# A transformer block with routed experts: cheaper norm sums, a new order in the attention output, router logits by token, and the last residual on GpSimd

### What is the reference?

```python
def _L0_attn_ref(x, w_q, w_k, w_v, w_o, b_o):
    q = (x @ w_q.T).reshape(B, S, H, hd).transpose(0, 2, 1, 3)   # k and v in the same way
    scores = jnp.einsum('bhqd,bhkd->bhqk', q, k) / jnp.sqrt(jnp.float32(hd))
    mask = prefix_lm_mask(NUM_PATCHES, S)                        # causal, first 196 keys open to each other
    attn = jax.nn.softmax(jnp.where(mask == 0, -jnp.inf, scores), axis=-1)
    ctx = jnp.einsum('bhqk,bhkd->bhqd', attn, v).transpose(0, 2, 1, 3).reshape(B, S, D)
    return ctx @ w_o.T + b_o

def _L0_ffn_ref(x, gate_w, gate_b, w1, b1, w3, b3, w2, b2, sw1, sb1, sw3, sb3, sw2, sb2):
    scores = jax.nn.softmax(xt @ gate_w.T, axis=-1)
    idx = jax.lax.top_k(scores + gate_b, 2)[1]
    weights = jnp.take_along_axis(scores, idx, axis=-1)
    # each expert, and the shared one for all tokens:
    #   swiglu((xt @ w1.T + b1) * (xt @ w3.T + b3)) @ w2.T + b2
    return routed + shared            # routed: the two experts' results by weight

x = x + _layernorm(_L0_attn_ref(_layernorm(x), ...))
x = x + _layernorm(_L0_ffn_ref(_layernorm(x), ...))
```

### What was edited?

In the preparation one mask of 128x32 replaces four. In the projection the four norm products go each to a strip of 32 partitions of its own, and stand between the two halves of the next chunk's product in place of behind the values of their own. The rows of ones that attention needs are filled from a smaller tile and stored during the stage before, and the first guard rows are loaded by ScalarE's queue. The attention output gets an unrolled order in which each step works on up to five chunks; the router takes the normed tokens unsplit, one product by token block, and its results stay in PSUM, so the transposes at the head of the routing are left out. In the experts the tails are read two chunks ahead (four buffers in place of three), and `x1` of six chunks is loaded during the first six routed chunks. In the last stage GpSimd adds the residual and SyncE issues the stores.

```diff
-                for m in range(4):
-                    at = m * (P // HD)
-                    own = heads_of[:, m, at:at + P // HD]
-                    nc.gpsimd.memset(own, 1.0).then_inc(iz, 1)
-                    pool.wait_ge(iz, 3 + 3 * m)
-                    nc.gpsimd.affine_select(out=own, in_=own, compare_op=ALU.is_ge, fill=0.0, base=0,
-                                            pattern=[[-HD, P // HD]], channel_multiplier=1).then_inc(iz, 1)
-                    pool.wait_ge(iz, 4 + 3 * m)
-                    nc.gpsimd.affine_select(out=own, in_=own, compare_op=ALU.is_ge, fill=0.0, base=HD - 1,
-                                            pattern=[[HD, P // HD]], channel_multiplier=-1).then_inc(iz, 1)
-                pool.wait_ge(iz, 2 + 3 * 4)
+                own = heads_of[:, 0:P // HD]
+                nc.gpsimd.memset(own, 1.0).then_inc(iz, 1)
+                pool.wait_ge(iz, 3)
+                nc.gpsimd.affine_select(out=own, in_=own, compare_op=ALU.is_ge, fill=0.0, base=0,
+                                        pattern=[[-HD, P // HD]], channel_multiplier=1).then_inc(iz, 1)
+                pool.wait_ge(iz, 4)
+                nc.gpsimd.affine_select(out=own, in_=own, compare_op=ALU.is_ge, fill=0.0, base=HD - 1,
+                                        pattern=[[HD, P // HD]], channel_multiplier=-1).then_inc(iz, 1)
+                pool.wait_ge(iz, 5)
...
+                def norm_sums(n, s):
+                    pe.wait_ge(squared[s], n * 2 + 2)
+                    for m in range(4):
+                        strip = slice(m * STRIP_W, (m + 1) * STRIP_W)
+                        last = nc.tensor.matmul(psT[strip, 0, :], heads_of[:], square[:, m], start=True, stop=True,
+                                                skip_group_check=True)
+                    last.then_inc(summed[s], 1)
+
                 def step(n, s, nxt, prv):
                     if prv is None:
                         turn(0, 0)
                     pe.wait_ge(lo_done[s], n + 1)
                     for side in range(2):
+                        if side == 1 and prv is not None:
+                            norm_sums(*prv)
...
-                    if nxt is not None:
-                        pe.wait_ge(lo_done[nxt[1]], nxt[0] + 1)
-                    else:
-                        pe.wait_ge(bounded[prv[1]], prv[0] + 1)
-                    pe.wait_ge(squared[s], n * 2 + 2)
-                    for m in range(4):
-                        last = nc.tensor.matmul(psT[0:2 * H, 0, :], heads_of[:, m], square[:, m],
-                                                start=(m == 0), stop=(m == 3))
-                    last.then_inc(summed[s], 1)
+                    if nxt is None:
+                        norm_sums(n, s)
...
-                    V.tensor_reduce(norms[:, bass.ds(n * 2 + s, 1)], psT[0:2 * H, 0, :], AX_X, ALU.max)\
+                    V.tensor_reduce(norms[:, bass.ds(n * 2 + s, 1)], psT[:, 0, :], AX_X, ALU.max)\
...
-        ones = ph.sb("ones", [GUARD, HALVES, SEQ])
+        ones = ph.sb("ones", [GUARD, CH])
...
         def load_ones(sp):
             sp.wait_ge(ones_made, 1)
             for s in range(2):
                 for h in range(2):
                     to = h * STRIP + SROWS
-                    sp.dma_start(ks[s][to:to + GUARD].bitcast(F32), ones[:]).then_inc(ones_set, 16)
+                    sp.dma_start(ks[s][to:to + GUARD].bitcast(F32).rearrange("r g (c t) -> r (g c) t", t=CH),
+                                 bcast(ones[:], 1, [GUARD, HALVES * BCH, CH])).then_inc(ones_set, 16)
+
+        def load_queries(sp):
+            load_parts(sp, 0, slice(0, 1), first[0], 0)
+            load_values(sp, 0, slice(0, 1), first[0])
+            load_ones(sp)
+
+        def load_keys(act):
+            load_parts(act, 0, slice(0, 1), first[0], 1)
...
-                load_ones(sp)
-                load_guard(0)
...
             @block.scalar
             def _(act):
+                load_guard(act, 0)
...
+        PROJECT, NORM, ADD, TURN_BACK, LOGITS = 1, 2, 3, 4, 5
+        STEPS = NCH + LOGITS
+
+        def chunk(c):
+            return 0 <= c < NCH
...
+                def store(c):
+                    sp.wait_ge(x1_done, c + 1)
+                    sp.dma_start(x1_scr[c], x1[c % 2][:]).then_inc(x1_stored[c % 2], 16)
+                    sp.wait_ge(x_normed, (c + 1) * TPC)
+                    sp.dma_start(tok_ch[c], xn[c % 2][:]).then_inc(xn_stored[c % 2], 16)
+
+                load_context(0)
+                for k in range(STEPS):
+                    if chunk(k + 1):
+                        load_context(k + 1)
+                    if chunk(k - ADD + 2):
+                        load_x(k - ADD + 2)
+                    if chunk(k - ADD):
+                        store(k - ADD)
...
+                def turn_back(c):
+                    pe.wait_ge(x_normed, (c + 1) * TPC)
+                    if c:
+                        pe.wait_ge(n_kept, c)
+                    transposes(nc, psN, xn[c % 2], ident).then_inc(n_turned, 1)
+
+                def router(c):
+                    pe.wait_ge(n_kept, c + 1)
+                    for j in range(TPC):
+                        for m in range(KT):
+                            last = nc.tensor.matmul(logits[:, c * TPC + j], nt[c % 2][:, m, j * P:(j + 1) * P],
+                                                    gw[:, m], start=(m == 0), stop=(m == KT - 1))
+                    last.then_inc(g_done, 1)
+
+                for k in range(STEPS):
+                    if chunk(k - PROJECT):
+                        projection(k - PROJECT)
+                    if chunk(k):
+                        turn(k)
+                    if chunk(k - TURN_BACK):
+                        turn_back(k - TURN_BACK)
+                    if chunk(k - LOGITS):
+                        router(k - LOGITS)
...
+                for k in range(STEPS):
+                    if chunk(k - NORM):
+                        first_norm(k - NORM)
+                    if chunk(k):
+                        context_hi(k)
+                    if chunk(k - TURN_BACK):
+                        keep_normed(k - TURN_BACK)
+                    if chunk(k - ADD):
+                        second_norm(k - ADD)
...
-                def normed_lo(n, s):
-                    dve.wait_ge(n_hi[s], n + 1)
-                    V.tensor_tensor(nt[s][1][:], psN[:], nt[s][0][:].bitcast(F32), ALU.subtract)\
...
+                for k in range(STEPS):
+                    if chunk(k - ADD):
+                        residual(k - ADD)
+                    if chunk(k - PROJECT):
+                        add_bias(k - PROJECT)
+                    if chunk(k):
+                        context_lo(k)
...
-                for t in range(NT):
-                    last = nc.tensor.transpose(psl[:, t], logits[:, t * P:(t + 1) * P], ident[0:E, 0:E])
-                last.then_inc(by_token, 1)
...
-        TAILS = 3
+        TAILS = 4
...
+                read_tails(NCH + 1)
                 for c in range(NCH, NEC):
-                    if c + 1 < NEC:
-                        read_tails(c + 1)
+                    if c + 2 < NEC:
+                        read_tails(c + 2)
                     add(c)
...
+                        if c - NCH < EARLY:
+                            sp.dma_start(x1_early[:, c - NCH], x1_scr[c - NCH]).then_inc(x1_early_loaded, 16)
...
-        x1 = [ph.sb(f"x1_{i}", [P, TPC, D]) for i in range(IN)]
+        later = [ph.sb(f"x1_{i}", [P, TPC, D]) for i in range(IN)]
+        x1 = [x1_early[:, c] if c < EARLY else later[c % IN][:] for c in range(NCH)]
...
+        def store(eng, c):
+            eng.wait_ge(done, c + 1)
+            eng.dma_start(out_ch[c], res[c % OUT][:]).then_inc(stored[c % OUT], 16)
+
         with nc.Block() as block:
             @block.sync
             def _(sp):
@@ -1782,17 +1756,27 @@
                     if c >= IN:
                         sp.wait_ge(normed, (c - IN + 1) * TPC)
                     sp.dma_start(acc[c % IN][:], sum_ch[c]).then_inc(loaded[c % IN], 16)
-                    if c >= IN:
-                        sp.wait_ge(done, c - IN + 1)
-                    sp.dma_start(x1[c % IN][:], x1_scr[c]).then_inc(x1_loaded[c % IN], 16)
+                    if c >= EARLY:
+                        if c >= EARLY + IN:
+                            sp.wait_ge(done, c - IN + 1)
+                        sp.dma_start(x1[c], x1_scr[c]).then_inc(x1_loaded[c % IN], 16)
+                    if c >= 2:
+                        store(sp, c - 2)
+                for c in range(NCH - 2, NCH):
+                    store(sp, c)
+                for i in range(OUT):
+                    sp.wait_ge(stored[i], NCH // OUT * 16)
 
             @block.gpsimd
             def _(pool):
+                pool.wait_ge(x1_early_loaded, EARLY * 16)
                 for c in range(NCH):
-                    pool.wait_ge(done, c + 1)
```

(173 more changed lines are left out.)

119 lines of the change are left out of this document (21 added, 98 removed).

### What did one profiled run look like?

How to read it: one execution, slowest core, us unless ns; L and a number is a source line. 1 busy time by engine, 2 the same in 40 slices (tenths; PEclk the granted TensorE clock), 3 DMA queues, 4 the chain that set the end, 5 groups by cost and what they waited for, 6 DMA issues and landing times. The chain is left out here.

```text
span 2499.7 us, 37800 instructions
## 1 busy us (share of the span) xinstructions
PE 2164.5 (87%) x14101; PEld 1305.1 (52%) x14101; DVE 1323.4 (53%) x2087; ACT 1789.6 (72%) x2267; POOL 679.0 (27%) x709
## 2 busy tenths in 40 slices
PE   5995999999999999999957738999989999999930
PEld 4872333333333333333335527888877777777720
DVE  4663222222222222222228856988877787778848
ACT  4664999999999999999936625555556555556524
POOL 1111000000000000000003317873356555555531
PEclk9997999999999999999979968999999999999965
DMA  5876655555555555544016618896565665666548
GB/s 186 292 279 166 111 91 89 90 90 90 90 95 95 95 95 94 95 70 69 10 63 206 223 57 298 292 290 224 144 154 136 157 158 131 153 156 161 129 114 314
DMA packets 204202, 365.72 MB, mean 146 GB/s; under 512 B 18680, under 2 KB 141176, under 8 KB 195192
## 3 DMA queue, kind: packets, MB, share of 16 engines
q1 hardware_dynamic: 161040, 299.45, 44.6%
q0 software_dynamic: 34256, 55.20, 11.8%
q10 hardware_dynamic: 8736, 8.78, 1.1%
HBM read 219.81 MB, written 143.42 MB: 145 GB/s over the span
## 5 line engine op out<-in xcount | busy, mean ns | idle before, releaser
L956 ACT ACTIVATE att_prob<-att_scores 128x1024 f32<-128x1024 f32 (+2 forms) x1152 | 1022.7, 1052 | 44.0 <-PE att_scores L908 36.7
L927 PE MATMUL att_out<-att_prob,att_va 128*32 128x512 f32 (+3 forms) x5120 | 592.4, 544 | 14.7 <-DVE att_prob L988 14.7
L908 PE MATMUL att_scores<-att_qs,att_ks 50*128 50x512 f32 (+3 forms) x2560 | 471.3, 434 | 22.0 <-DMA att_qs<-guard 20.5
L908 PEld LDWEIGHTS att_scores<-att_qs,att_ks 50*128 50x128 f32 x2560 | 213.7, 185 | 505.5 <-ACT att_prob L956 429.5
L988 DVE SCALAR_TENSOR_TENSOR att_prob<-att_prob,att_tri 128x512 f32<-128x512 f32 x224 | 144.8, 689 | 614.0 <-ACT att_prob L956 614.0
L1525 POOL DMA_INDIRECT sums<-moe_y,moe_token x156 | 321.9, 2064 | 326.2 <-ACT moe_y L1680 290.5
L1587 PE MATMUL moe_ps<-moe_xt_hi,moe_w_hi 128*128 128x512 f32 x880 | 357.4, 406 | 0.6 <-DVE moe_u L1725 0.6
L1587 PE MATMUL moe_ps<-moe_xt_hi,moe_w_lo 128*128 128x512 f32 x880 | 354.0, 402 | 0.0
L1587 PE MATMUL moe_ps<-moe_xt_lo,moe_w_hi 128*128 128x512 f32 x880 | 352.2, 400 | 0.0
L851 POOL DMA_DIRECT2D ctx_scr<-att_cout x64 | 48.2, 753 | 1002.6 <-DVE att_cout L1006 962.1
L1653 ACT ACTIVATE moe_h<-moe_ps,moe_wb 128x512 f32<-128x512 f32 x220 | 149.0, 678 | 152.3 <-PE moe_ps L1587 145.6
(11 more groups left out here) (203 smaller groups left out, 3077.6 us busy)
## 6 DMA issues: line engine op xcount, KB each, us to landing
moe_wraw<-w_experts SPq DMA_DIRECT2D x55, 1412.0 KB, 7.7
qk_parts<-proj_qk SPq DMA_DIRECT2D x64, 512.0 KB, 4.0
att_qs<-qk_parts SPq DMA_DIRECT2D x180, 128.0 KB
att_ks<-qk_parts SPq DMA_DIRECT2D x180, 128.0 KB
rows_in<-att_zeros SPq DMA_DIRECT2D x13, 1548.0 KB, 20.4
moe_xin<-rows_in SPq DMA_DIRECT2D x39, 516.0 KB, 4.4
proj_xin<-x SPq DMA_DIRECT2D x16, 512.0 KB, 3.9
v_scr<-proj_va SPq DMA_DIRECT2D x16, 512.0 KB, 3.3
```

What stands on the lines that cost most here:

```text
L908: last = nc.tensor.matmul(pss[e % SBUFS][:, h, at:at + CH - q0], ks[s][rows, half, kt * P:(kt + 1) * P], qs[s][rows, half, c * CH + q0:(c ...
L927: last = nc.tensor.matmul(pso[k % 2][strip, q0:], va[team % 2][:, kt, strip], prob[u % PBUFS][:, h, at:at + CH - q0], start=(kt == 0), sto ...
L956: nc.scalar.activation(prob[u % PBUFS][:, half * 2:half * 2 + 2, start:], pss[e % SBUFS][:, :, start:], ACT.Exp, scale=HD ** -0.5)\
```

### How fast was the old version?

| what | value |
|---|---|
| median of three runs | 2495.66 us (2494.31 to 2499.34) |
| profiled execution, its own time | 2501.52 us |
| its span in the trace | 2499.7 us |
| TensorE busy | 2164.5 us, 87% |
| ScalarE busy | 1789.6 us, 72% |
| VectorE busy | 1323.4 us, 53% |
| GpSimd busy | 679.0 us, 27% |
| mean granted TensorE clock | 0.943 |

### Faster or slower?

New time over old: 0.9634, so faster.

The changed kernel takes 2405.05 us (median of four runs, 2404.59 to 2405.32) against 2496.16 us before (2494.31 to 2499.34): a ratio of 0.9634, 95% interval 0.9617 to 0.965, or 91 us less. The profiled execution of after has a span of 2403.4 us, that of before 2499.7 us; that one took 2501.5 us, 5 us more than the median, so the traces show a little more gain than the times.

The account below looks back on a forecast made before the run. TensorE was taken to bound the routed chunks and projection, VectorE the attention output. Terms 42 + 22 + 6 + 9 + 3 + 2 - 2 = 82 us saved gave 2414 us, 8 in 10 between 2388 and 2448.

Parts of the forecast that it names:

- biggest piece: Routed chunks of the experts: tails read one chunk earlier let the row load go sooner, saving 42 of TensorE's 48.8 us wait.
- The last stage: Last stage: stores ahead of later loads in SyncE's order set a round of about 4.3 to 4.5 us; 2 us lost.
- GpSimd's add: Last stage: the residual add on GpSimd was estimated at 1.2 to 2.7 us, from its fill for each of three operands.
- The attention output and the routing: Attention output: one split less a chunk and fewer mutual waits, 22 us; router's transposes ahead of the route removed, 6 us.
- the transposes ahead of the routing: Before the route: the router's 64 transposes go, where VectorE waited 9.2 us; 6 us saved.
- The projection: Projection, bound by TensorE: four norm products go to separate strips and leave the chunk's end, 0.6 us by 16, about 9.
- The head of attention: Head of attention: TensorE waits 20.5 us for guard and ones rows; the ones are stored earlier, saving 3 us.
- the preparation: Start of the kernel: fewer constants, saving 2 us.

### Why was the prediction right, and where it was not?

The prediction was 2414 us with a range of 2388 to 2448, and the kernel takes 2405 against 2496 before. Its biggest piece was the right one. Two of its terms were far off, in opposite directions, and largely cancelled, so that it came within 9 us is in part luck.

**The main cause: the tails of the routed chunks are read one chunk earlier.** Before, GpSimd copied the tails of chunk c + 1 out of the row buffer only behind the four scatter-adds of chunk c - 1, and SyncE could not load new rows into that buffer until then; TensorE, which bounds the experts, waited for them 48.8 us in 18 waits. With this one thing put back in the changed kernel the time was 2475.5 us against 2405.1; as the only change to the kernel before it gave 2424.9 against 2491.8. So it is worth 67 to 70 of the 91 us.

**Its size was 42 us in the sum, and the experts gained 76 in the traces.** The step that failed is that only TensorE's wait for the rows was counted, and less than all of it. From the first transpose of the first routed chunk to that of the last, 38 chunks with the same 3041 products, TensorE's busy time and the granted clock are, in the kernel before and in the changed one:

```profile
1730.70:2359.80 629.10, 579.74 (x3041) 491.80 (x3039) 499.68 (x535) 370.29 (x526) 323.58 (x213) 0.97 0.60 149
1685.60:2241.10 555.50, 555.50 (x3041) 478.44 (x3040) 496.01 (x532) 364.39 (x522) 337.65 (x212) 1.00 0.70 175
```

So 49 us of idle time are gone, and the same products take 24 us less. The second part was missing from the prediction. About 20 us of it are the granted clock, 0.97 against 1.00 (0.03 of 629 us); what the other 4 us are is open. In the kernel before the clock falls behind 13 of the 18 waits for the rows, here behind one of 2.31 us that ends at 1925.43 us, seen in its windows of 4 us:

```profile
1920.00:1924.00 4.00, 3.12 (x16) 2.28 (x14) 3.41 (x5) 2.33 (x7) 0.98 (x3) 1.00 0.70 129
1924.00:1928.00 4.00, 2.57 (x12) 2.29 (x13) 3.36 (x4) 1.95 (x4) 2.52 (x2) 0.79 1.04 407
1928.00:1932.00 4.00, 4.00 (x15) 3.18 (x15) 1.33 (x3) 2.50 (x2) 3.39 (x3) 0.78 0.57 66
1932.00:1936.00 4.00, 4.00 (x20) 3.27 (x19) 3.97 (x4) 2.08 (x3) 3.91 (x3) 1.00 0.29 33
```

A share of 0.79 is a mix of the two levels, 2.4 and 1.2 GHz; the two windows together give away 1.7 us. After a wait of 2.33 us that ends at 1893.40 the windows from 1896 to 1924 show 1.00, so not each wait brings it about. With the tails read early these 38 chunks have 1.00 throughout.

**The last stage was to lose 2 us, and it lost 24.** The prediction did see that each store now stands ahead of a later load in SyncE's order, and took 4.3 to 4.5 us a chunk for the round of add, store, load, statistics and normalisation. The round takes some 12 us, so that figure holds only if three chunks share it, and this is the step that failed: two do. ScalarE takes the root of chunk c + 1 before it normalises chunk c, so the normalisation of c waits for the load of c + 1 too, which stands behind the store of c - 2: an add every 5.85 us against 4.03 before. With the normalisation put first the kernel took 2394.4 us (5.35 us an add), with the stores issued by GpSimd in place of SyncE 2388.6 (4.66 us), with stores and adds both back 2379.4 (3.95 us). With the adds back on VectorE and the stores left with SyncE it took 2432.2 us (7.86 us), since VectorE works in order and the round then held for each chunk. So the order of stores and loads is the main cost, and once the stores are out of SyncE's order, the add on GpSimd in place of VectorE costs about 9 us more (2388.6 against 2379.4).

**GpSimd's add was given 1.2 to 2.7 us and takes 2.34; that it stops VectorE was missed.** The Trainium skill, GPSIMD Engine Reference, 3.1 Elementwise, has a two-input float32 add of 2048 elements at 1.96 times VectorE's time; the rows here have 2342 against 1226 ns, 1.91 times. That small operations of VectorE are held until the add ends is shown with ScalarE's normalisation put first, by a 128x4 product that takes 1979 ns on the mean in place of 162. The Trainium skill, SBUF — State Buffer, Who interferes with whom, states the rule, that an operation of VectorE with two SBUF inputs contends with a GpSimd instruction that reads SBUF and that the one that comes second is blocked for the whole of the other; by that rule the product waits for the end of the add, and the trace agrees (both end at 2345.4 us). In the changed kernel as it stands the adds mostly run while no such operation of VectorE is due, so the hold costs little there: its variance takes 314 ns on the mean against 170, 2.3 us in all, and its products of 128x4 keep their 162 ns:

```profile
L1819 DVE TENSOR_SCALAR comb_var<-comb_mv 128x4 f32<-128x4 f32 x16 | 5.0, 314 | 0.6
```

**The attention output and the routing were to gain 28 us and gained 34.** VectorE bounds both versions (73.49 us busy of 80 after, 95.56 of 110 before), without one of its 1.2 us splits a chunk and with fewer mutual waits. The prediction took some 10.4 us a chunk before; from one residual add to the next it was 9.1 us on the mean (1309.1 to 1445.2 us, 15 intervals), and 7.5 after (1292.5 to 1404.3), which is 24 of the 34 us. The full-precision router products, 35.9 us of TensorE in all, fit beside it. No run parts the new order from the router products, so how the gain is shared between them stays open. That the transposes ahead of the routing were worth 6 us was not tested alone either, and VectorE's wait there did not get shorter: it is 14.4 us against 9.2, now for the end of the router products, while from the last residual add to the routing's first reduction it takes 17.5 us against 21.1.

**The projection was to gain 9 us and gained 5.** The norm products shrank as thought (16.4 to 6.4 us in all, 0.62 us a chunk), but a chunk got only 0.30 us shorter, from 10.72 to 10.42 us (the loads of x, 96.5 us for nine chunks before and 93.8 after). TensorE now waits at the start of a chunk for ScalarE's squares, 4.2 us in 12 waits between 40 and 185 us; before, its norm products waited for them 2.7 us in 12 waits. That is 1.5 of the 4 us that are missing; what the others are is open. The head of attention (3 us predicted, 3.3 found) and the preparation (2 and 2.2) came out as summed.

### What carries over to other kernels?

Look at what frees the buffer of a late load, not at the load: a copy of a few bytes that stood behind long transfers in GpSimd's order cost a stage bound by TensorE some 70 us, about a quarter of it through the clock. Before a store is moved into a queue that also issues loads, follow the round through every engine that works in order: store, next load, statistics, normalisation, result; the number of chunks that share that round sets the period. An add moved from VectorE to GpSimd to unload VectorE may still stop VectorE while it runs.

### What did the runs show of the hardware that was not expected?

- A wait of TensorE of 2.3 us in a stretch that is otherwise busy can be followed by a stretch at the lower clock (0.79 and 0.78 in two windows of 4 us, 1.7 us given away), and another wait as long is not; in the kernel before it was so behind 13 of 18 waits of 2.3 to 4.1 us.
- While GpSimd adds two tiles of 128x1024 (2.34 us), VectorE's product of 128x4 from SBUF takes 1979 ns on the mean in place of 162 with the normalisation put first, and its operation of 128x4 with one tile and constants 1351 ns on the mean in place of 170 with the stores issued by GpSimd; reciprocals and statistics of the same stretch keep their 0.18 and 0.41 us.
- Four products of 128x512 in bf16, each to its own strip of 32 partitions, keep TensorE busy for 0.40 us together, against 1.02 us one after the other.
